# Another order of the stages of a software-pipelined RWKV and FP4 kernel, without its identity matmuls

**Profile.** The page is one execution under the profiler, slowest core; times in us unless marked ns, Lnnn a source line. Parts: engine busy times, 40 slices in busy tenths (PEclk is TensorE's granted clock), DMA queues, the critical chain, the costliest instruction groups (busy, mean ns, idle before and its releaser), DMA issues.

```text
span 2979.4 us, 79123 instructions
## 1 busy us (share of the span) xinstructions
PE 2761.5 (93%) x32963; PEld 2198.4 (74%) x32963; DVE 2361.1 (79%) x5345; ACT 1382.3 (46%) x2771; POOL 1283.8 (43%) x1457
## 2 busy tenths in 40 slices
...
GB/s 150 14 5 9 12 12 5 9 13 12 12 13 12 5 9 12 12 12 13 12 5 9 12 12 12 12 12 5 10 12 12 12 12 12 5 9 12 9 8 7
...
## 3 DMA queue, kind: packets, MB, share of 16 engines
...
## 4 chain that ended last, share of the span: by engine, by line
PE 61%; DVE 22%; ACT 8%; issue 5%; POOL 3%; ACTq 0%; DVEq 0%; DMA 0%; POOLq 0%
PE ps_all L1456 10%; PE ps_all L1268 9%; PE ps_all L1276 8%; PE ps_all L1470 6%; PE ps_all L1507 5%; PE ps_all L1489 5%; PE ps_all L1374 4%; DVE sxrk L1130 3%; DVE att L1136 2%; PE ps_all L1260 2%; DVE stats L1028 2%; ACT mixin L916 2%; DVE chan L1074 2%; PE ps_all L1306 2%; PE ps_all L1400 1%
## 5 line engine op out<-in xcount | busy, mean ns | idle before, releaser
L758 POOL TENSOR_TENSOR mixin<-mixin,hT_tm 128x512 f32<-128x512 f32 x320 | 390.4, 1231 | 351.8 <-DVE mixin L1095 351.8
L1456 PE MATMUL ps_all<-chan,cwk 128*128 128x256 f32 x1536 | 374.3, 390 | 8.5 <-DVE chan L1074 5.4
L1130 DVE TENSOR_TENSOR sxrk<-sxrk,dec 128x512 f32<-128x512 f32 x384 | 274.4, 714 | 88.0 <-PE ps_all L1374 84.9
L1470 PE MATMUL ps_all<-cwv,chan 128*128 128x256 f32 x1536 | 343.2, 380 | 0.0
L1456 PEld LDWEIGHTS ps_all<-chan,cwk 128*128 128x128 f32 x1536 | 283.1, 191 | 63.3 <-issue 20.2
L1470 PEld LDWEIGHTS ps_all<-cwv,chan 128*128 128x128 f32 x1536 | 290.0, 191 | 38.5 <-ACT chan L858 0.3
L738 POOL TENSOR_TENSOR rstd<-var,powc 128x2 f32<-128x2 f32 x224 | 188.2, 840 | 240.0 <-DVE var L1034 239.0
L1095 DVE SCALAR_TENSOR_TENSOR mixin<-ps_all,vcol,sxrk 128x256 f32<-128x256 f32 x640 | 270.0, 475 | 23.0 <-PE ps_all L1306 11.1
L1374 PEld LDWEIGHTS ps_all<-sxrk 64*62 64x62 f32 (+1 forms) x10240 | 155.6, 124 | 131.1 <-issue 130.9
L777 POOL TENSOR_TENSOR lora<-S,dec 128x256 f32<-128x256 f32 x128 | 91.1, 712 | 345.7 <-DVE S L1145 345.1
L1374 PE MATMUL ps_all<-sxrk 64*62 64x32 f32 (+1 forms) x10240 | 188.3, 212 | 37.4 <-DVE att L1136 36.9
...
## 6 DMA issues: line engine op xcount, KB each, us to landing
...
```

The source lines that it names most:

```text
L758: pool.tensor_tensor(m, m, hT["tm", l][:, :, :, 1:P + 1].rearrange("p k c t -> p (k c) t"), ALU.add).then_inc(ev["mixed"][b], 1)
L1130: v.tensor_tensor(rko, rko, t, ALU.mult).then_inc(ev["rk_lev"][b], 1)
L1456: ins = pe.matmul(bank(b, "ck", lj, "k")[:, m * TT:(m + 1) * TT], cwk[:, l, k, n:n + P], k_in[:, k, :], start=(k == 0), stop=(k == KC - 1))
L1470: ins = pe.matmul(bank(b, "cv", l, "v")[:, c * D:(c + 1) * D], relu[t // 2][:, t % 2, c * P:(c + 1) * P], cwv[:, l, t, :], start=(t == 0), ...
```

**Old kernel.**

| | value |
|---|---|
| time, median of 3 (lowest, highest) | 2982.19 us (2981.06, 2983.44) |
| profiled execution, its own time | 2981.14 us |
| span of its trace | 2979.4 us |
| mean granted TensorE clock | 0.983 |
| TensorE matmuls busy | 2761.5 us, 93% |
| TensorE weight loads busy | 2198.4 us, 74% |
| VectorE busy | 2361.1 us, 79% |
| ScalarE busy | 1382.3 us, 46% |
| GpSimd busy | 1283.8 us, 43% |
| longest chain, by engine | PE 61%, DVE 22%, ACT 8%, issue 5%, POOL 3% |

**Task.**

```python
def _time_mix(x, p):
    sx = _shift(x) - x
    xxx = x + sx * p['x_maa']
    mix = jnp.tanh(xxx @ p['tm_w1']).reshape(b * t, 5, E)            # E = 32
    mix = jnp.einsum('nfe,fed->fnd', mix, p['tm_w2']).reshape(5, b, t, d)
    mw, mk, mv, mr, mg = mix                                          # wx = x + sx * (p['w_maa'] + mw), ...
    r, k, v, g = jax.nn.sigmoid(rx @ p['Wr']), kx @ p['Wk'], vx @ p['Wv'], jax.nn.silu(gx @ p['Wg'])
    w = jnp.exp(-jnp.exp(p['time_decay'] + jnp.tanh(wx @ p['td_w1']) @ p['td_w2']))
    out = _wkv(r, k, v, w, p['time_first'])                           # scan over t: state = state * w_t + k_t v_t
    return group_norm(out) * g @ p['Wo']

def _channel_mix(x, p):
    sx = _shift(x) - x
    k = jnp.square(jax.nn.relu((x + sx * p['ck_maa']) @ p['cWk']))    # 768 wide
    return jax.nn.sigmoid((x + sx * p['cr_maa']) @ p['cWr']) * (k @ p['cWv'])

for i in range(2):
    x = x + _time_mix(_ln(x, p['ln1_w']), p)
    x = x + _channel_mix(_ln(x, p['ln2_w']), p)

h = jax.nn.silu(fp4_linear(x, w_gate)) * fp4_linear(x, w_up)          # 704 wide
y = fp4_linear(h, w_down)
```

**Change tried.** It changes tables and nothing else; the stages, their instructions and what they compute are the same, except for the stages `warm.n`, which are all gone. `ORDER` has another order for each engine (it also begins at another point of the period). Behind level 2 of stream 1 TensorE now does `ht.1`, `turn.cm` and `dn` before level 3 (before: `ht.1` alone), and behind level 2 of stream 0 only `mix` of stream 1 (before: `turn.tm` and `gu.0.1`). The order of the evictions follows on the other engines. `SECOND` names other stages for the second shared bank. `HEAD` and `TAIL` are written anew in all four lists and go one period further into the steady order. Cut to the period's tables, the first lines of the filling list, the end of the draining list and the set of banks:

```diff
--- before.py
+++ after.py
@@ -24,166 +24,164 @@
 ORDER = {
-    PE: """4/4 gu.1.1; 1/2 lev.1; 0/1 yt; 3/3 cr cv; 0/1 wo; 1/2 pv lev.2; 4/4 ht.1; 1/2 lev.3; 2/1 turn.cm; 4/4 dn; 1/2
-        pg; 2/1 ck.0; 0/0 turn.tm; 1/2 lev.4; 2/1 ck.1 ck.2; 0/0 mix; 1/2 lev.5; 0/0 mf.0 mf.1 mf.3 mf.2; 1/2 lev.6; 2/1
-        cr; 1/2 kt; 0/0 pw1; 1/2 so ov; 0/0 pk pr pw2; 1/2 yt; 2/1 cv; 1/2 wo; 4/3 xt; 0/0 lev.1; 4/3 gu.0.0; 0/0 pv
-        lev.2; 1/1 turn.tm; 4/3 gu.0.1; 0/0 lev.3; 3/2 turn.cm; 0/0 pg; 1/1 mix mf.0 mf.1 mf.3 mf.2; 3/2 ck.0; 0/0
-        lev.4; 1/1 pw1; 3/2 ck.1; 1/1 pk; 0/0 lev.5; 1/1 pr; 4/3 ht.0; 0/0 lev.6; 1/1 pw2; 0/0 kt; 4/3 gu.1.0; 0/0 so
-        ov; 3/2 ck.2""",
-    DVE: """0/1 h0; 1/3 lev.3; 0/1 lna.tm; 2/2 cmix; 0/1 lnb.tm; 4/5 dn; 4/4 lna.out; 1/3 pg lev.4; 0/1 mix; 4/4 lnb.out x2;
-        1/3 lev.5; 0/1 mf.0; 1/3 lev.6; 0/1 mf.1; 4/4 lna.ffn; 1/3 st.0; 0/1 mf.3 mf.2; 1/3 st.1 gna; 4/4 lnb.ffn; 1/3
-        gnb; 4/4 hf qa.x qc.x; 2/2 cv; 0/1 mf.4; 1/3 wo; 1/2 lna.tm; 0/1 lev.1; 3/3 lna.cm; 1/2 lnb.tm; 4/4 gu.0.0; 3/3
-        lnb.cm; 0/1 lev.2; 4/4 gu.0.1; 1/2 mix; 0/1 lev.3; 4/4 qa.0; 3/3 cmix; 1/2 mf.0 mf.1 mf.3; 0/1 pg lev.4; 1/2
-        mf.2; 4/4 qc.0; 0/1 lev.5 lev.6; 4/4 gu.1.0; 0/1 st.0 st.1; 1/2 mf.4; 0/1 gna gnb; 4/4 gu.1.1 qa.1; 1/2 lev.1;
-        4/4 qc.1; 3/3 cv; 0/1 wo; 2/1 lna.cm; 1/2 lev.2; 2/1 lnb.cm; 0/0 lna.in lnb.in""",
-    AC: """0/3 kt; 1/4 pw2; 0/3 gna; 3/5 ck.2; 4/6 gu.1.1; 0/3 yt; 4/6 qa.1; 3/5 cr; 4/6 ht.1; 2/3 turn.cm; 1/4 pv pg; 0/2
-        turn.tm; 2/3 ck.0 ck.1 ck.2; 0/2 mix; 2/3 cr; 1/4 kt; 0/2 pw1; 1/4 gna; 0/2 pk pr; 1/4 yt; 4/5 qa.x; 0/2 pw2;
-        4/5 xt gu.0.0; 1/3 turn.tm; 0/2 pv; 4/5 gu.0.1; 3/4 turn.cm; 1/3 mix; 0/2 pg; 4/5 qa.0; 3/4 ck.0; 1/3 pw1; 3/4
-        ck.1; 1/3 pk; 4/5 ht.0; 1/3 pr; 4/5 gu.1.0""",
-    POOL: """4/5 lna.out; 0/2 mf.0; 1/4 st.0; 0/2 mf.1; 1/4 st.1; 0/2 mf.3; 4/5 lna.ffn; 1/4 gnb; 0/2 mf.2; 1/4 yt; 2/3 cv;
-        0/2 mf.4; 1/3 lna.tm; 0/2 tot; 3/4 lna.cm; 1/3 mix; 3/4 cmix; 1/3 mf.0 mf.1; 0/2 st.0; 1/3 mf.3; 0/2 st.1 gnb;
-        1/3 mf.2 mf.4 tot; 0/2 yt; 3/4 cv; 2/2 lna.cm; 0/1 lna.in; 2/2 cmix; 0/1 lna.tm; 4/5 dn; 0/1 mix""",
+    PE: """0/1 lev.4; 1/2 pk pr; 4/4 ht.0; 0/1 lev.5; 4/4 gu.1.0; 0/1 lev.6; 1/2 pw2; 0/1 kt; 3/3 ck.2; 0/1 so ov; 1/2 lev.1; 4/4
+        gu.1.1; 3/3 cr; 0/1 yt; 3/3 cv; 0/1 wo; 1/2 pv lev.2; 4/4 ht.1; 2/1 turn.cm; 4/4 dn; 1/2 lev.3; 2/1 ck.0; 1/2 pg; 0/0
+        turn.tm; 2/1 ck.1 ck.2; 1/2 lev.4; 0/0 mix; 1/2 lev.5; 0/0 mf.0 mf.1 mf.3 mf.2; 1/2 lev.6; 2/1 cr; 1/2 kt; 0/0 pw1;
+        1/2 so ov; 0/0 pk pr pw2; 1/2 yt; 2/1 cv; 1/2 wo; 4/3 xt; 0/0 lev.1; 4/3 gu.0.0; 0/0 pv; 1/1 turn.tm; 4/3 gu.0.1; 3/2
+        turn.cm; 0/0 lev.2; 1/1 mix; 0/0 lev.3; 1/1 mf.0 mf.1 mf.3 mf.2; 3/2 ck.0; 0/0 pg; 3/2 ck.1; 1/1 pw1""",
+    DVE: """1/3 wo; 1/2 lna.tm; 3/3 lna.cm; 4/4 gu.0.0; 1/2 lnb.tm; 3/3 lnb.cm; 0/1 lev.1; 4/4 gu.0.1; 1/2 mix; 0/1 lev.2; 3/3
+        cmix; 4/4 qa.0; 1/2 mf.0; 0/1 lev.3; 1/2 mf.1 mf.3; 0/1 pg; 1/2 mf.2; 4/4 qc.0; 0/1 lev.4 lev.5; 4/4 gu.1.0; 0/1
+        lev.6; 1/2 mf.4; 0/1 st.0 st.1 gna; 4/4 gu.1.1; 0/1 gnb; 4/4 qa.1; 1/2 lev.1; 4/4 qc.1; 3/3 cv; 0/1 wo; 2/1 lna.cm
+        lnb.cm; 1/2 lev.2; 0/0 lna.in lnb.in h0; 2/1 cmix; 0/0 lna.tm lnb.tm; 4/4 dn; 4/3 lna.out; 1/2 lev.3 pg; 0/0 mix; 4/3
+        lnb.out; 1/2 lev.4; 4/3 x2; 1/2 lev.5; 0/0 mf.0; 1/2 lev.6; 0/0 mf.1 mf.3; 4/3 lna.ffn; 1/2 st.0; 0/0 mf.2; 1/2 st.1
+        gna; 4/3 lnb.ffn; 1/2 gnb; 4/3 hf qa.x qc.x; 2/1 cv; 0/0 mf.4""",
+    AC: """1/2 pk; 3/3 ck.1; 4/4 ht.0; 1/2 pr; 4/4 gu.1.0; 1/2 pw2; 0/1 kt; 3/3 ck.2; 0/1 gna; 4/4 gu.1.1; 0/1 yt; 3/3 cr; 4/4
+        qa.1 ht.1; 1/2 pv; 2/1 turn.cm ck.0; 1/2 pg; 0/0 turn.tm; 2/1 ck.1; 0/0 mix; 2/1 ck.2 cr; 1/2 kt gna; 0/0 pw1 pk pr;
+        1/2 yt; 4/3 qa.x; 0/0 pw2; 4/3 xt gu.0.0; 1/1 turn.tm; 4/3 gu.0.1; 3/2 turn.cm; 0/0 pv; 1/1 mix; 3/2 ck.0; 4/3 qa.0;
+        0/0 pg; 1/1 pw1""",
+    POOL: """1/2 mf.4 tot; 0/1 yt; 3/3 cv; 2/1 lna.cm cmix; 0/0 lna.in lna.tm; 4/4 dn; 0/0 mix; 4/3 lna.out; 0/0 mf.0; 1/2 st.0;
+        0/0 mf.1; 4/3 lna.ffn; 1/2 st.1; 0/0 mf.3; 1/2 gnb; 0/0 mf.2; 1/2 yt; 2/1 cv; 0/0 mf.4; 1/1 lna.tm; 3/2 lna.cm; 0/0
+        tot; 1/1 mix; 0/0 st.0; 3/2 cmix; 1/1 mf.0 mf.1 mf.3; 0/0 st.1; 1/1 mf.2; 0/0 gnb""",
 }
 
-WARM = [(7, 6), (7, 9), (7, 6), (7, 1), (5, 4), (7, 6), (7, 6), (6, 2), (6, 1), (7, 2), (7, 9), (7, 13), (5, 2)]
+WARM = []
 HEAD_BLOCKS, TAIL_BLOCKS = 5, 3
 HEAD = {
-    PE: """0/0 turn.tm; 0/5 mods; 0/0 mix mf.0 mf.1 mf.3 mf.2 pw1 pk pr pw2 lev.1 pv lev.2; 0/7 warm.0; 0/0 lev.3 pg lev.4; 0/7
...
+    PE: """0/0 turn.tm mix mf.0 mf.1 mf.3; 0/5 mods; 0/0 mf.2 pw1 pk pr pw2 lev.1 pv lev.2 lev.3 pg lev.4 lev.5 lev.6 kt so ov;
+        0/6 wt.0.0; 0/0 yt wo; 0/6 wt.0.1 wt.1.0 wt.1.1; 0/2 turn.cm ck.0; 1/0 turn.tm; 0/2 ck.1 ck.2; 1/0 mix mf.0 mf.1 mf.3
+        mf.2; 0/2 cr; 1/0 pw1 pk pr pw2; 0/2 cv; 0/6 wt.2.0 wt.2.1; 1/0 lev.1 pv; 0/6 wt.2.2; 0/1 turn.tm; 1/0 lev.2; 0/1 mix;
+        1/0 lev.3; 0/1 mf.0 mf.1 mf.3; 1/0 pg lev.4; 0/1 mf.2 pw1; 1/0 lev.5; 0/1 pk; 1/0 lev.6; 0/1 pr; 1/0 kt so ov; 0/1
+        pw2; 1/0 yt; 0/1 lev.1 pv lev.2; 1/0 wo; 0/1 lev.3 pg; 1/2 turn.cm ck.0 ck.1; 2/0 turn.tm; 0/1 lev.4; 1/2 ck.2; 2/0
...
 TAIL = {
...
-        lev.2; -2/3 cr cv; -1/1 lev.3 pg lev.4; -3/4 ht.1; -1/1 lev.5; -3/4 dn; -1/1 lev.6 kt so ov yt wo; -2/4 xt gu.0.0;
-        -1/3 turn.cm; 0/7 warm.8; -2/4 gu.0.1; -1/3 ck.0 ck.1 ck.2; -2/4 ht.0 gu.1.0 gu.1.1; -1/3 cr cv; -2/4 ht.1 dn; -1/4
-        xt; 0/7 warm.9; -1/4 gu.0.0 gu.0.1 ht.0 gu.1.0 gu.1.1; 0/7 warm.10 warm.11; -1/4 ht.1; 0/7 warm.12; -1/4 dn""",
...
+        ht.0; -1/1 pw2; -3/4 gu.1.0; -2/3 ck.2; -1/1 lev.1; -3/4 gu.1.1; -2/3 cr cv; -1/1 pv; -3/4 ht.1; -1/1 lev.2; -3/4 dn;
+        -1/1 lev.3 pg lev.4 lev.5 lev.6 kt so ov yt wo; -2/4 xt gu.0.0 gu.0.1; -1/3 turn.cm ck.0 ck.1; -2/4 ht.0 gu.1.0; -1/3
+        ck.2; -2/4 gu.1.1; -1/3 cr cv; -2/4 ht.1 dn; -1/4 xt gu.0.0 gu.0.1 ht.0 gu.1.0 gu.1.1 ht.1 dn""",
...
-SECOND = """0 mf.2 m; 2 turn.cm x; 2 ck.0 k; 2 ck.2 k; 3 turn.cm x; 3 ck.0 k; 3 ck.1 k; 3 ck.2 k; 3 cv v; 4 gu.0.0 g; 4 gu.0.1 g; 4 ht.0
-    b; 4 gu.1.0 u; 4 gu.1.1 u; 4 ht.1 b"""
+SECOND = """0 mf.2 m; 0 so t; 2 ck.1 k; 2 cv v; 3 ck.0 k; 3 ck.1 k; 3 cv v; 3 turn.cm x; 4 dn o; 4 gu.0.0 g; 4 gu.0.1 g; 4 gu.1.0
+    u; 4 gu.1.1 u; 4 ht.0 b; 4 ht.1 b"""
 SECOND = {" ".join(x.split()) for x in SECOND.split(";")}
```

More of the change, by code:

```diff
@@ new lines @@
+    PE: """0/0 turn.tm mix mf.0 mf.1 mf.3; 0/5 mods; 0/0 mf.2 pw1 pk pr pw2 lev.1 pv lev.2 lev.3 pg lev.4 lev.5 lev.6 kt so ov;
[3 more added lines that the diff above has]
+        pw2; 1/0 yt; 0/1 lev.1 pv lev.2; 1/0 wo; 0/1 lev.3 pg; 1/2 turn.cm ck.0 ck.1; 2/0 turn.tm; 0/1 lev.4; 1/2 ck.2; 2/0
+        mix; 0/1 lev.5; 2/0 mf.0 mf.1 mf.3 mf.2; 0/1 lev.6; 1/2 cr; 0/1 kt; 2/0 pw1; 0/1 so ov; 2/0 pk pr pw2; 0/1 yt; 1/2 cv;
+        0/1 wo; 2/0 lev.1 pv; 1/1 turn.tm; 0/3 turn.cm; 2/0 lev.2; 1/1 mix; 2/0 lev.3; 1/1 mf.0 mf.1 mf.3 mf.2; 2/0 pg; 0/3
+        ck.0; 2/0 lev.4; 1/1 pw1; 0/3 ck.1; 2/0 lev.5; 1/1 pk pr; 2/0 lev.6 kt; 1/1 pw2; 2/0 so ov; 0/3 ck.2; 1/1 lev.1; 0/3
+        cr; 2/0 yt; 0/3 cv; 2/0 wo; 1/1 pv lev.2; 2/2 turn.cm; 1/1 lev.3 pg; 2/2 ck.0 ck.1; 1/1 lev.4; 3/0 turn.tm; 1/1 lev.5;
+        2/2 ck.2; 3/0 mix; 1/1 lev.6; 3/0 mf.0 mf.1 mf.3; 2/2 cr; 1/1 kt; 3/0 mf.2 pw1; 1/1 so ov; 3/0 pk pr pw2; 1/1 yt; 2/2
+        cv; 1/1 wo; 0/4 xt; 3/0 lev.1; 0/4 gu.0.0; 3/0 pv; 2/1 turn.tm; 0/4 gu.0.1; 1/3 turn.cm; 3/0 lev.2; 2/1 mix; 3/0
+        lev.3; 2/1 mf.0 mf.1 mf.3 mf.2; 3/0 pg; 1/3 ck.0; 2/1 pw1 pk; 1/3 ck.1; 2/1 pr; 3/0 lev.4; 2/1 pw2; 0/4 ht.0; 3/0
+        lev.5; 0/4 gu.1.0; 3/0 lev.6; 1/3 ck.2; 3/0 kt; 2/1 lev.1; 3/0 so ov; 0/4 gu.1.1; 1/3 cr; 3/0 yt; 1/3 cv; 3/0 wo; 2/1
+        pv lev.2; 0/4 ht.1; 2/1 lev.3 pg; 3/2 turn.cm; 0/4 dn; 2/1 lev.4; 4/0 turn.tm; 3/2 ck.0; 2/1 lev.5; 3/2 ck.1 ck.2; 4/0
+        mix; 2/1 lev.6; 4/0 mf.0 mf.1 mf.3; 3/2 cr; 2/1 kt; 4/0 mf.2 pw1; 2/1 so ov; 4/0 pk pr pw2; 2/1 yt; 3/2 cv; 2/1 wo;
+        1/4 xt; 4/0 lev.1; 1/4 gu.0.0; 4/0 pv; 3/1 turn.tm; 1/4 gu.0.1; 2/3 turn.cm; 4/0 lev.2; 3/1 mix; 4/0 lev.3; 3/1 mf.0
+        mf.1 mf.3 mf.2; 2/3 ck.0; 4/0 pg; 2/3 ck.1; 3/1 pw1""",
@@ new lines @@
+    DVE: """0/0 lna.in lnb.in h0 lna.tm lnb.tm mix mf.0 mf.1 mf.3; 0/5 centre.0 mods; 0/0 mf.2 mf.4; 0/5 norm.0; 0/0 lev.1; 0/5
+        grid.0; 0/0 lev.2; 0/5 norm.1; 0/0 lev.3 pg lev.4 lev.5 lev.6 st.0 st.1 gna gnb; 0/5 grid.1; 0/0 wo; 0/2 lna.cm
+        lnb.cm; 1/0 lna.in lnb.in h0; 0/2 cmix; 1/0 lna.tm lnb.tm; 0/5 centre.1; 1/0 mix mf.0 mf.1 mf.3; 0/5 norm.2; 1/0 mf.2;
+        0/5 grid.2; 0/2 cv; 1/0 mf.4; 0/1 lna.tm lnb.tm; 1/0 lev.1; 0/1 mix; 1/0 lev.2 lev.3; 0/1 mf.0 mf.1; 1/0 pg lev.4; 0/1
+        mf.3; 1/0 lev.5 lev.6 st.0; 0/1 mf.2; 1/0 st.1 gna gnb; 0/1 mf.4 lev.1 lev.2; 1/0 wo; 1/2 lna.cm lnb.cm; 2/0 lna.in
+        lnb.in h0; 1/2 cmix; 2/0 lna.tm lnb.tm; 0/1 lev.3; 2/0 mix; 0/1 pg lev.4 lev.5; 2/0 mf.0; 0/1 lev.6; 2/0 mf.1 mf.3;
```

(31 more changed lines are left out.)

206 lines of the change are left out of this document (76 added, 130 removed).

**Effect.** Slower: a run takes 0.84% more time than it did.

| | before | after |
|---|---|---|
| time, median | 2982.82 us (2981.06 to 2984.80) | 3008.45 us (3006.03 to 3010.12) |
| ratio to before, 95% interval | | 1.0084 (1.0072 to 1.0096) |
| span of the trace | 2979.4 us | 3004.3 us |
| mean granted TensorE clock | 0.983 | 0.974 |
| TensorE matmuls busy | 2761.5 us | 2758.1 us |

The account below looks back on a forecast made before the run. TensorE was taken to bound the steady stretch. From 2982 us, 24 us came off for the steady periods and 2 us were added at the ends (3 and 5 lost, about 6 given back): 2960 us, range 2935 to 2985.

Parts of the forecast that it names:

- strongest other side: Steady stretch and ends: new distances and shared banks make equally long waits, ends lose some 12 us; 2994 us, slower 0.14.
- the three old waits go: TensorE, steady periods: waits of 0.80 (level 3), 0.59 (low-rank product) and 0.29 us (64-wide projection) vanish, together 1.7 us a period.
- The stage that was to become tight by the change: Level 3 of the other layer: 1.03 + 0.65 us of tanh's matmuls alone cover a need of about 0.87 + 0.80 us.
- moved evictions should cost some tenths: Steady periods: evictions placed elsewhere in the order cost some tenths of a us per period.
- net 1.0 us a period: Steady periods: 1.0 us a period taken as net gain, from 1.7 us of removed waits less new costs.
- 24 us gained: Steady stretch: 1.0 us net over 24 steady periods, so -24 us.
- period of 88.3 us: Steady stretch: one period read from the timeline, 1001.01 to 1089.29 us, with TensorE as the bound.
- the loss of the identity stages: Both ends: without identity matmuls the clock is lower, adding some 3 us in the tail and 5 in the head.
- The forecast for the tail: Draining end: some 3 us added because the identity matmuls that ran in a wait are gone.
- the new lists give back 6 us: Head and tail: the new lists, with the same better order of neighbours, give back about 6 us.

**Why the prediction was wrong.**

The forecast was 2960 us (2935 to 2985), faster with a chance of 0.77. Measured were 3008.45 us, 0.84% slower. The forecast's own strongest other side, that the new distances turn into waits as long as those removed, is what happened; it was held less likely and priced at 2994 us.

**Right: the three old waits go, 1.7 us a period.** Waits of TensorE of 0.80 us (level 3), 0.59 us (first low-rank product) and 0.29 us (64-wide projection) were forecast to vanish, and in the steady periods of the trace after none of the three places waits for more than 0.12 us. The stage that was to become tight by the change, level 3 of the other layer, doesn't wait either. (A small slip: VectorE was busy for 83% of the steady stretch and not 82%; nothing hangs on it.)

**Wrong, the step that failed: "moved evictions should cost some tenths", net 1.0 us a period.** Against the 1.7 us that go, the forecast allowed for some 0.7 us of new waits. But the new order has new waits of about the same sum. The transposes of channel mixing wait 1.27 us, level 1 waits 0.53 us instead of 0.22, and the product ahead of the tanh 0.27 us. Over 22 periods all gaps of TensorE of more than 0.1 us add up to 62.0 us before and 69.6 us after; without the irregular stalls they are 60.8 and 62.6 us, so the regular waits only changed places. The median period went from 86.65 to 86.85 us, and instead of 24 us gained the 24 periods lost 11.7.

The reason is that a chain on other engines stood behind the wait that was removed. From the output projection of one stream to the transposes of channel mixing, VectorE adds (0.68 us), takes statistics (0.75), waits for GpSimd's root (0.71) and normalizes (0.73); with the small steps this makes 4.5 us in either kernel. Before, TensorE filled them with the value projection, level 2, `ht.1`, 0.80 us of waiting and level 3. After, level 3 is out of this stretch, so TensorE idles 1.27 us and does level 3's 0.64 us later. The forecast checked what followed each level and not what the stage that moved forward needed. With level 3 put back into the stretch, and on VectorE the eviction of level 2 put back into the wait for GpSimd, the period fell to 86.54 us and the 24 periods to 2084.8 us, where three kernels with the new order have 2094.6 to 2095.2 and three with the old order 2081.4 to 2082.9. The kernel took 3001.68 us (ratio 1.0071, 1.0054 to 1.0088, against 1.0084, 1.0072 to 1.0096, so in the whole time the gain is not sharp).

**Missed: irregular stalls.** They are no term of the forecast, which took its period of 88.3 us from one that held a 1.24 us stall for "issue" (no engine that the profile shows ended it); the median is 86.65. This didn't enter the sum, but it hid what such stalls cost. Before, the 24 periods exceed 24 medians by 3.4 us, after by 10.2. After, the attention and state products and level 1 follow each other on TensorE, 128 matmul records and as many weight loads in about 2.7 us, and level 1 stalled 0.8 to 1.2 us in five of 22 periods. With level 1 behind the gate and up products no stall was left at level 1 (two elsewhere) and the excess was 4.1 us. But the median period grew to 87.00 us and the time stayed (3009.12 us). The traces speak for waits for instructions: between 400 and 2700 us, all 48 such stalls of over 0.5 us, in ten of the eleven traces, end 1.20 to 1.59 us behind the landing of a 16 KB packet of an instruction queue, and such packets land only every 10 us or so. Of the 642 gaps of over 0.5 us that an engine's work ended, 11 do. No run changed how instructions are fetched. The Trainium skill, "Runtime: NRT & Kernel Launch", section "Instruction fetch mechanics", says that an engine's instructions arrive in blocks of 16 KiB and that this is hidden behind the issue. The trace agrees on the block (264 packets for 4.33 MB before); that it is always hidden doesn't fit these stalls.

**Too large: the loss of the identity stages.** It was put at 8 us, 3 in the tail and 5 in the head. Taken out of the kernel before they cost 3.6 us (ratio 1.0012, 1.0003 to 1.0022), and put back into the kernel after they brought nothing (3008.88 us). The forecast for the tail was too small: the last product alone took 7.51 us instead of 5.42, and in the kernel before without them draining and end grew by 5.9 us in the trace. That for the head was too large. Before the first down projection, the lower clock lasts 92 us after and 65 us before. But without the identity stages the kernel before shows 89 us of it and starts its first down projection only 1.6 us later. Up to 345 us TensorE waits for VectorE for 62 us there, which may hide the slower products; no run tested that.

**Wrong: the new lists give back 6 us.** The forecast worked this term out from no row. The filling costs 8.0 us (first down projection at 348.8 instead of 340.8 us; 351.5 to 352.3 us in five other kernels with the same filling lists, with or without the identity products). Up to 345 us TensorE is busy for 264 us instead of 275 (first the kernel before, then after; behind the window and its length stand busy times, TensorE's first, and the third number from the end is the granted clock):

```profile
0.00:345.00 345.00, 274.54 (x3205) 212.68 (x3206) 229.00 (x491) 132.26 (x263) 135.95 (x188) 0.91 0.13 40
0.00:345.00 345.00, 263.75 (x3073) 200.87 (x3073) 221.80 (x476) 129.84 (x258) 133.32 (x187) 0.87 0.13 39
```

In the same stretch its waits for the evictions of the levels (L1374 before, L1372 after) rose from 11.0 to 18.5 us:

```profile
PE ps_all L1374 <- DVE att L1136: 11.0, 11, 2.1
PE ps_all L1372 <- DVE att L1134: 18.5, 11, 5.6
```

Which stage's place does it stays open. The likeliest one, VectorE's weight quantization between levels 2 and 3 of the first block, was moved back, and the first down projection came another 3.5 to 7 us later. The price of the draining lists (3.1 us from the 25th to the last down projection) was not separated either: with these lists in the kernel before, the seam between old order and new list alone cost 6.6 us.

**The main cause:** the new order traded 1.7 us of waits in each period for 1.9 us of others, led by the 1.27 us wait at the transposes of channel mixing, so that the 24 us that were to come from the steady periods never came. With the irregular stalls the 24 periods became 11.7 us longer; undoing that one exchange on both engines took 9.8 us of them back in the trace. The other half of the loss lies at the ends: the filling adds 8 us (8 to 11.5 over the traces with the same filling lists), by a stage that stays open, the draining 3 us and the slow last product 2 us.
